# Gated cross-attention and quantised MLP block: proj's rounded rows added in pairs, a new order of work, bias additions behind the last transpose

## Chip, cores, metric

One Trainium2 chip, all 8 cores, each with its own four batches of 32 and its own copy of the weights. Nothing passes between cores. The metric is the device time of the slowest core in microseconds, median of the runs.

## Reference, cut to what matters

`x` is (32, 256, 512), `ctx` (32, 256, 512), `w_fc` (2048, 512), `w_proj` (512, 2048).

```
a   = gelu_tanh(layernorm(x) @ ctx.T) @ ctx          # per batch
x   = x + tanh(g_xattn) * a
h   = q(layernorm(x)) @ q(w_fc).T + b_fc             # q: blocks of 32 share an exponent, 3 mantissa bits
h   = gelu(h)                                        # exact
x   = x + tanh(g_ffn) * (q(h) @ q(w_proj).T + b_proj)
```

## The kernel before

Each engine runs a hand-written list of calls; a list is its engine's order, and semaphores join the lists. A core holds 1024 tokens as eight tiles of 128 (`m`), two to a batch.

**Attention.** `load_x`, `load_cols`, `load_rows` and `load_fc` are issued by SP in one list. VectorE takes statistics (`stats1`) and normalises tiles 0 to 3 (`norm1`), ScalarE tiles 4 to 7. TensorE transposes each tile (`turn("xn", m)`), ScalarE copies the transpose out of PSUM (`copy`), TensorE forms `scores` and `mix(m)`, VectorE adds the result to `x` (`residual1(m)`) and takes new statistics (`stats2`, `moments2`), which POOL turns into a scale (`rstd_2`) and ScalarE applies (`norm2`). Between these TensorE transposes the 16 tiles of `w_fc` (`turn("fc", t)`), rounding them by adding and taking off a magic number that VectorE makes of the weights' largest magnitudes (`fc_max`, `fc_magics`), which ScalarE prepares (`magnitudes_fc`). Transposes use two PSUM banks in turn, in the order of the table `TURNS`.

**Rounded tokens.** VectorE finds block maxima (`x_max`), steps (`x_steps`), integers (`x_int`) and rounded values (`x_rounded(b)`), batch by batch. SP then issues a DMA transpose of the batch (`turn_x(b)`, L235) into `xqT`. `fc(0, t)`, 16 of them, need batches 0 and 1 in `xqT`, `fc(1, t)` need batches 2 and 3: `fc(1, 0)` waits for the last two transposes.

**Proj weights.** `magnitudes_proj` and `proj_max`, `proj_other`, `proj_fill(half)` fill `projT` with a shift; POOL's `add_proj(c)` (L315) adds the raw weights to it by an accumulating DMA of 512 KB, which rounds them; `proj_rounded(half)` takes the shift off. In `block_sums` TensorE sums the 16 rounded rows of `projT` (L456, `minus16` as weights), and `weight_sums` keeps that sum in `wsum`. `take_off_shift` uses it to take the hidden shift out of a result.

**Hidden.** `gelu(g, t)` and `magnitudes(g, n)` on ScalarE, `hidden_max`, `hidden_shift(g)` on VectorE. For group 0 VectorE fills `hq` with the shift (`fill_with_shift`) and POOL's `add_hidden(1..3)` (L321) add the hidden values by DMA; `round_hidden` does the rest on VectorE. `project(g, n, m)` are the last matmuls: `project(0, n, m)` with `n` from 1 wait for `add_hidden(n)`.

**Bias.** `gate_bias` scales `b_proj` on POOL (L326), `add_bias(g)` adds it to `x` by an accumulating DMA of 1024 KB (L332). POOL's DMAs all go to the software queue q0; SP's, loads and transposes, to the hardware queue q1. Both share a core's 16 DMA engines.

Of the kernel before, what the change touches and what calls it, by code (L numbers as in the profile page):

```python
# [4 lines left out]
P = 128  # L5
F32 = mybir.dt.float32
BF16 = mybir.dt.bfloat16
# [44 lines left out]
TURNS = [("xn", 0), ("xn", 1), ("xn", 2), ("fc", 0), ("xn", 3), ("xn", 4), ("xn", 5), ("fc", 1), ("fc", 2),  # L52
# [10 lines left out]
def gated_block(nc, x_dram, cols_dram, rows_dram, g_xattn, g_ffn, fc_dram, b_fc, proj_dram, b_proj, out_dram):  # L63
    place = {}

    with ExitStack() as stack:
# [45 lines left out]
        y = sb_over("y", [P, GT, D], F32, "xqT")  # L112
        xq = sb("xq", [P, RING * MB, D], BF16)
# [56 lines left out]
        sums_ready, wsum_ready = sem("sums_ready"), sem("wsum_ready")  # L170
# [39 lines left out]
        def _(sp):  # L210
# [43 lines left out]
            load_cols(1)  # L254
            load_rows(1)
            load_x(3)
            load_fc(3)
            load_cols(2)
            load_rows(2)
            load_fc(4)  # L260
            load_cols(3)
            load_proj(0)
            load_proj(1)
            load_proj_bias()
            load_rows(3)
            load_proj(2)
            load_proj(3)
            turn_x(1)
            load_fc_bias()
            turn_x(0)  # L270
            turn_x(2)
            turn_x(3)
            store(0)
            store(2)
            store(3)
            store(1)
            store(4)
            store(5)
# [6 lines left out]
        def _(pool):  # L285
# [80 lines left out]
            add_bias(1)  # L366
            add_result(0)
            add_result(2)
            add_result(1)
# [3 lines left out]
        def _(pe):  # L373
# [118 lines left out]
            scores(0, 1)  # L492
            turn("fc", 0)
            mix(0)
            turn("xn", 3)
# [5 lines left out]
            turn("fc", 1)  # L501
            mix(2)
            turn("fc", 2)
            mix(3)
            turn("fc", 3)
            scores(2, 0)
            turn("xn", 6)
# [6 lines left out]
            turn("fc", 6)  # L514
            mix(4)
            turn("fc", 7)
            turn("fc", 8)
            mix(5)
            turn("fc", 9)
            turn("fc", 10)  # L520
            mix(6)
            turn("fc", 11)
            mix(7)
            turn("fc", 12)
            turn("fc", 13)
            turn("fc", 14)
# [19 lines left out]
            block_sums()  # L546
# [12 lines left out]
            fc(1, 14)  # L559
            project(0, 0, 3)  # L560
            project(0, 0, 0)
            fc(1, 15)
            project(0, 0, 1)
            project(0, 1, 3)
            project(0, 0, 2)
            project(0, 1, 0)
            project(0, 1, 2)
            project(0, 1, 1)
            project(0, 2, 3)
            take_off_shift(0, 3)  # L570
            project(0, 2, 2)
            project(0, 2, 0)
            project(0, 2, 1)
            take_off_shift(0, 1)
            take_off_shift(0, 0)
            project(0, 3, 0)
            take_off_shift(0, 2)
            project(0, 3, 2)
            project(0, 3, 1)
            take_off_shift(1, 1)  # L580
            take_off_shift(1, 3)
            project(1, 0, 3)
            take_off_shift(1, 2)
            take_off_shift(1, 0)
            project(1, 0, 0)
            project(1, 0, 1)
            project(0, 3, 3)
            project(1, 1, 0)
            project(1, 2, 0)
            project(1, 0, 2)  # L590
            project(1, 1, 3)
            project(1, 2, 3)
            project(1, 3, 0)
            project(1, 1, 2)
            project(1, 3, 3)
            project(1, 1, 1)
            project(1, 4, 3)
            project(1, 2, 2)
            project(1, 2, 1)
            project(1, 4, 0)  # L600
            project(1, 5, 3)
            project(1, 3, 2)
            project(1, 3, 1)
            project(1, 5, 0)
            project(1, 6, 0)
            project(1, 4, 1)
            project(1, 7, 0)
            project(1, 5, 1)
            project(1, 6, 1)
            project(1, 6, 3)  # L610
            project(1, 4, 2)
# [3 lines left out]
            project(1, 7, 2)  # L615
            project(1, 7, 3)

        @block.scalar
        def _(act):
# [83 lines left out]
            copy("xn", 2)  # L703
            magnitudes_fc(1)
            gelu1(0)
            norm1(4)
            copy("fc", 0)
            norm1(5)
            copy("xn", 3)
            magnitudes_fc(2)  # L710
            copy("xn", 4)
            copy("xn", 5)
            norm2(0)
            gelu1(1)
            norm2(1)
            copy("fc", 1)
            norm1(6)
            copy("fc", 2)
            norm1(7)
            magnitudes_fc(3)  # L720
            copy("fc", 3)
            copy("xn", 6)
            copy("xn", 7)
            magnitudes_fc(4)
            norm2(2)
            copy("fc", 4)
            norm2(3)
            gelu1(2)
            copy("fc", 5)
# [406 lines left out]
```

## Time and profile before

| | us |
|---|---|
| median of 3 runs | 137.46 (137.04 to 138.02) |
| profiled execution | 137.23 |
| its span, slowest core (core 3) | 135.4 |
| spans of all cores | 132.6 to 135.4 |
| busy on core 3: TensorE | 113.2 |
| VectorE | 91.0 |
| ScalarE | 80.3 |
| POOL | 26.2 |

The 1.83 us between the span and the profiled execution's time lie outside the instructions. TensorE is the busiest engine, and the times below are us from the span's start on core 3 unless another core is named.

### The profile page before, as it was taken

Reading aid. Unit: us, or ns where it says so; the run is one execution under the profiler, and the core shown is the slowest. Engines: PE = TensorE matmul, PEld = TensorE weight load, DVE = VectorE, ACT = ScalarE, POOL = GpSimd, SP = SyncE. Lnnn points to the kernel's source line nnn. Section 1 sums busy time; section 2 is a strip of 40 time slices with the busy share of each in tenths; the row PEclk is TensorE's granted clock in tenths of the full one; section 3 lists DMA queues with packets and bytes.
Section 4 is the critical chain, followed back from the end, with each engine's and each line's share of the span. In section 5 each row is a group of like instructions: output and inputs, shape, how many; then the busy total and the mean of one; then the engine's idle time right before and its main releaser. Section 6 shows DMA issues by size and latency. Waiting matters only on the chain.

```text
span 135.4 us, 1743 instructions; the slowest of 8 cores (132.6 to 135.4 us)
## 1 busy us (share of the span) xinstructions
PE 113.2 (84%) x618; PEld 66.1 (49%) x618; DVE 91.0 (67%) x170; ACT 80.3 (59%) x108; POOL 26.2 (19%) x51
## 2 busy tenths in 40 slices
PE   0157769999999999999997602999999999999990
PEld 0147654785798776595432200344444444444430
DVE  1376282889889999889999990029940689990242
ACT  4025564677788698989899960628899911420000
POOL 2043300142050500360750000000370000360000
PEclk9999977999999999999999975799999999999998
DMA  3999999999999999299999996000099999299434
GB/s 108 225 309 212 380 305 371 307 369 306 356 308 148 302 332 206 43 120 136 129 127 126 184 164 103 0 0 5 0 129 134 139 158 193 38 175 253 191 119 184
DMA packets 11341, 25.03 MB, mean 185 GB/s; under 512 B 5060, under 2 KB 5060, under 8 KB 10436
## 3 DMA queue, kind: packets, MB, share of 16 engines
q1 hardware_dynamic: 8688, 18.10, 45.8%
q0 software_dynamic: 2640, 6.82, 34.6%
q8 instruction: 5, 0.08, 0.2%
q14 instruction: 4, 0.03, 0.1%
q10 hardware_dynamic: 4, 0.00, 0.0%
HBM read 14.95 MB, written 2.10 MB: 126 GB/s over the span
## 4 chain that ended last, share of the span: by engine, by line
PE 65%; DMA 17%; DVE 10%; issue 2%; SPq 1%; ACT 1%; DVEq 0%
PE ps_o L430 11%; PE ps_o L481 10%; DMA fc_raw<-w_fc_dram 9%; DMA xqT<-xq 8%; PE ps_h L414 8%; PE ps_h L447 6%; PE ps_t L481 5%; PE ps_t L447 5%; PE ps_h L481 5%; PE ps_t L394 4%; DVE xmax L851 3%; PE ps_o L456 3%; PE ps_t L396 2%; PE ps_t L395 2%; DVE pabs L909 2%
## 5 line engine op out<-in xcount | busy, mean ns | idle before, releaser
L447 PE MATMUL ps_h<-xqT,fcT 128*128 128x512 bf16 x64 | 16.6, 403 | 8.4 <-issue 7.2
L394 PE MATMUL ps_t<-eye,fc_raw 128*128 128x128 f32 x64 | 15.6, 284 | 1.9 <-issue 1.9
L430 PE MATMUL ps_o<-ctx,act 128*128 128x512 f32 x32 | 16.5, 642 | 0.0
L666 ACT ACTIVATE habs<-hid 128x1024 bf16<-128x1024 bf16 x16 | 16.3, 1066 | 0.0
L414 PE MATMUL ps_h<-norm,ctx 128*128 128x256 f32 (+1 forms) x80 | 16.2, 352 | 0.0
L447 PE MATMUL ps_t<-xqT,fcT 128*128 128x512 bf16 x64 | 15.3, 379 | 0.0
L481 PE MATMUL ps_o<-projT,hq 128*128 128x512 bf16 x64 | 14.8, 379 | 0.0
L447 PEld LDWEIGHTS ps_h<-xqT,fcT 128*128 128x128 bf16 x64 | 6.3, 103 | 17.3 <-issue 11.4
L656 ACT ACTIVATE hid<-ps_h,fc_bias 128x512 f32<-128x512 f32 x16 | 10.7, 692 | 6.4 <-PE ps_h L447 6.4
L396 PE MATMUL ps_t<-minus,fcmagic 128*128 128x128 bf16 x64 | 14.3, 224 | 0.0
L395 PE MATMUL ps_t<-eye,fcmagic 128*128 128x128 bf16 x64 | 14.3, 223 | 0.0
L414 PEld LDWEIGHTS ps_h<-norm,ctx 128*128 128x128 f32 x80 | 13.0, 202 | 1.1 <-ACT norm L630 0.2
L656 ACT ACTIVATE hid<-ps_t,fc_bias 128x512 f32<-128x512 f32 x16 | 10.8, 691 | 3.2 <-PE ps_t L447 3.2
L988 DVE TENSOR_TENSOR hq<-hid,hshift 128x1024 bf16<-128x1024 f32 (+2 forms) x9 | 11.5, 1340 | 0.0
L630 ACT CAST fcT<-ps_t 128x512 bf16<-128x512 f32 x16 | 9.1, 581 | 3.5 <-PE ps_t L396 3.5
L394 PEld LDWEIGHTS ps_t<-eye,fc_raw 128*128 128x128 f32 x64 | 9.2, 144 | 3.6 <-issue 3.3
L885 DVE TENSOR_TENSOR fcabs<-fcabs 128x512 bf16<-128x512 bf16 (+5 forms) x25 | 8.0, 321 | 3.7 <-ACT fcabs L673 3.0
L447 PEld LDWEIGHTS ps_t<-xqT,fcT 128*128 128x128 bf16 x64 | 6.3, 98 | 7.5
L481 PEld LDWEIGHTS ps_o<-projT,hq 128*128 128x128 bf16 x64 | 6.3, 98 | 7.5
L673 ACT ACTIVATE fcabs<-fc_raw 128x2048 bf16<-128x2048 bf16 (+1 forms) x5 | 7.8, 1570 | 3.1 <-DMA fc_raw<-w_fc_dram 3.1
L630 ACT COPY norm<-ps_t 128x512 f32<-128x512 f32 x8 | 4.5, 580 | 8.5 <-PE ps_t L385 8.5
L827 DVE SCALAR_TENSOR_TENSOR x<-ps_o,gate,x 128x512 f32<-128x512 f32 x8 | 6.0, 749 | 4.7 <-PE ps_o L430 4.6
(87 smaller groups left out, 185.2 us busy)
## 6 DMA issues: line engine op xcount, KB each, us to landing
fc_raw<-w_fc_dram SPq DMA_DIRECT2D x3, 1024.0 KB, 21.0
x<-x_dram SPq DMA_DIRECT2D x4, 512.0 KB, 7.9
ctx<-cols_dram SPq DMA_DIRECT2D x4, 512.0 KB, 19.1
ctx<-rows_dram SPq DMA_DIRECT2D x4, 512.0 KB, 19.8
proj_front<-w_proj_dram SPq DMA_DIRECT2D x2, 1024.0 KB, 26.5
proj_tail<-w_proj_dram SPq DMA_DIRECT2D x2, 1024.0 KB, 28.0
x<-proj_bias POOLq DMA_DIRECT2D x2, 1024.0 KB, 15.2
out_dram<-x SPq DMA_DIRECT2D x8, 256.0 KB, 2.1
```

Source lines behind the costliest of these rows:

```text
L394: pe.matmul(out, fc_raw[:, n, k * P:(k + 1) * P], eye[:], is_transpose=True, start=True, stop=False)
L395: pe.matmul(out, magic, eye16[:], start=False, stop=False)
L396: mm = pe.matmul(out, magic, minus16[:], start=False, stop=True)
L414: mm = pe.matmul(ps_h[:, b % RING, c * S + tokens.start:c * S + tokens.stop], cols[:, b, k, c * P:(c + 1) * P], xnT[:, b % RING, k, tokens ...
L430: mm = pe.matmul(ps_o[:, m % (RING * MB), :], act1[:, b, c, (m % MB) * P:(m % MB + 1) * P], rows[:, b, c, :], start=(c == 0), stop=(c == F ...
L447: mm = pe.matmul(hidden_bank(t), fcT[:, t, k, :], xqT[:, GT * g:GT * (g + 1), k, :], start=(k == 0), stop=(k == KT - 1))
L481: mm = pe.matmul(result_bank(GT * g + m), hq[g][:, t, m * P:(m + 1) * P], projT[:, :, t, :], start=(g == 0 and t == 0), stop=(last and t = ...
L630: nc.scalar.copy(dst, src).then_inc(copied, 1)
L656: nc.scalar.activation(hid[g][:, t, :], hidden_bank(t), ACT.Gelu, bias=fc_bias[:, t:t + 1]).then_inc(gelu_done, 1)
L666: nc.scalar.activation(habs[:, c % RING, 2 * k:2 * k + 2, :], upper(hid[g][:, t:t + 2, :]), ACT.Abs).then_inc(habs_ready, 1)
L885: nc.vector.tensor_tensor(fcabs[:, t:end, :half], fcabs[:, t:end, :half], fcabs[:, t:end, half:2 * half], ALU.max).then_inc(fcmax_done, 1)
L988: nc.vector.tensor_tensor(hq[g][:, at, :], hid[g][:, at, :], hshift[g][:].unsqueeze(1).broadcast_to([P, at.stop - at.start, TOK]), ALU.add ...
```

## The change

Three things. `block_sums` gets 8 matmuls instead of 16: VectorE adds row `t` and row `t + 8` of `projT` into a new tile `pairs` (`add_pairs`), laid over `x2n`. `add_bias` also waits for the last transpose, `xqT_in[3]`. And the lists of all five engines are written in another order. The diff, cut to its core:

```diff
-TURNS = [("xn", 0), ("xn", 1), ("xn", 2), ("fc", 0), ("xn", 3), ("xn", 4), ("xn", 5), ("fc", 1), ("fc", 2),
+TURNS = [("xn", 0), ("xn", 1), ("xn", 2), ("xn", 3), ("fc", 0), ("fc", 1), ("xn", 4), ("xn", 5), ("fc", 2),
...
+        pairs = sb_over("pairs", [P, NC, HT // 2, DC], BF16, "x2n")
...
             load_cols(0)
+            load_fc(0)
+            load_rows(0)
             load_x(2)
-            load_fc(0)
             load_fc(1)
-            load_rows(0)
...
                 pool.wait_ge(x2n_ready, MT)
+                pool.wait_ge(xqT_in[B - 1], 16)
                 pool.dma_start(x[:, GT * g:GT * (g + 1), :], proj_bias[:].unsqueeze(1).broadcast_to([P, GT, D]),
...
             rstd_2(1)
+            rstd_2(2)
+            rstd_2(3)
             gate_bias()
+            add_proj(1)
             add_proj(0)
-            rstd_2(2)
-            add_proj(1)
             add_proj(2)
-            rstd_2(3)
             add_proj(3)
...
-                pe.wait_ge(proj_ready, 2)
+                pe.wait_ge(pairs_done, 2)
                 pe.wait_ge(x2_ready, MT)
-                for t in range(HT):
-                    mm = pe.matmul(ps_o[:, GT - 1, :], minus16[:], projT[:, :, t, :], start=(t == 0), stop=(t == HT - 1))
+                for t in range(HT // 2):
+                    mm = pe.matmul(ps_o[:, GT - 1, :], minus16[:], pairs[:, :, t, :], start=(t == 0), stop=(t == HT // 2 - 1))
...
             copy("xn", 0)
+            magnitudes_fc(0)
+            copy("xn", 1)
             act.wait_ge(spare_done, 1)
             load_table(ACT.Gelu_apprx_tanh)
-            copy("xn", 1)
-            magnitudes_fc(0)
             copy("xn", 2)
...
+            def add_pairs(half):
+
+                at = slice(2 * half, 2 * half + 2)
+                dve.wait_ge(proj_ready, half + 1)
+                dve.wait_ge(xint_done, B)
+                nc.vector.tensor_tensor(pairs[:, at], projT[:, at, :HT // 2], projT[:, at, HT // 2:], ALU.add).then_inc(pairs_done, 1)
```

On TensorE, in the last third, the weight sums (`ps_o<-projT,minus`) stood in front of `fc(1, 2)` (`ps_t<-xqT,fcT` is a call or two of `fc`):

```order
L447 MATMUL ps_h<-xqT,fcT 128x512 x8
L456 MATMUL ps_o<-projT,minus 128x512 x16
L447 MATMUL ps_t<-xqT,fcT 128x512 x8
L447 MATMUL ps_h<-xqT,fcT 128x512 x8
L447 MATMUL ps_t<-xqT,fcT 128x512 x8
```

They now stand ahead of `fc(1, 15)`, and read `pairs`:

```order
L449 MATMUL ps_h<-xqT,fcT 128x512 x8
L449 MATMUL ps_t<-xqT,fcT 128x512 x4
L458 MATMUL ps_o<-pairs,minus 128x512 x8
L449 MATMUL ps_t<-xqT,fcT 128x512 x4
L483 MATMUL ps_o<-projT,hq_53 128x512 x32
```

So the sums are half as long, and 13 calls of `fc` later. On VectorE, around the last batch's rounding (`xq`), the second half's fill of `projT` stood ahead of all of it. Before, from that fill on:

```order
L930 COPY projT<-pshift 128x4096
L832 BN_STATS bn<-x 128x6
L837 BN_AGGR mv<-bn 128x2 x2
L851 TENSOR_REDUCE xmax<-x2n 128x32
L842 TENSOR_SCALAR xexp<-xmax 128x32
L859 TENSOR_SCALAR xstep<-xexp 128x32
L861 TENSOR_SCALAR xinv<-xstep 128x32
L869 TENSOR_TENSOR xq<-x2n,xinv 128x1024
L851 TENSOR_REDUCE xmax<-x2n 128x32
L875 TENSOR_TENSOR xq<-xq,xstep 128x1024
```

Now, from the end of batch 2's rounding on:

```order
L877 TENSOR_TENSOR xq<-xq,xstep 128x1024
L844 TENSOR_SCALAR xexp<-xmax 128x32
L861 TENSOR_SCALAR xstep<-xexp 128x32
L863 TENSOR_SCALAR xinv<-xstep 128x32
L959 TENSOR_TENSOR hmax<-habs 128x1024
L871 TENSOR_TENSOR xq<-x2n,xinv 128x1024
L877 TENSOR_TENSOR xq<-xq,xstep 128x1024
L848 TENSOR_SCALAR pshift<-pexp 128x256
L932 COPY projT<-pshift 128x4096
L937 TENSOR_TENSOR projT<-projT,pshift 128x4096
```

The fill that releases `add_proj(2)` and `add_proj(3)` now comes right behind batch 3's rounding, which releases the last transpose. The first half's fill, likewise, moved from ahead of `residual1(6)` to behind `moments2(3)`. On ScalarE, at the program's start (`norm<-ps_t` is a `copy` of a transposed token tile, `fcabs<-fc_raw` the magnitudes of the first two `w_fc` tiles), before:

```order
L630 COPY norm<-ps_t 128x4x128
L690 ACT_TABLE_LOAD
L690 ACTIVATE spare<-power 128x1
L630 COPY norm<-ps_t 128x4x128
L673 ACTIVATE fcabs<-fc_raw 128x1024
```

and now:

```order
L632 COPY norm<-ps_t 128x4x128
L675 ACTIVATE fcabs<-fc_raw 128x1024
L632 COPY norm<-ps_t 128x4x128
L692 ACT_TABLE_LOAD
L692 ACTIVATE spare<-power 128x1
```

The magnitudes, which wait for a load, now stand ahead of the second copy and of the table load.

## Rows read from the trace of the kernel before

**Rows 1.** The page, part 2: the granted clock in 40 slices of the span
```profile
PEclk9999977999999999999999975799999999999998
```
**Rows 2.** Waits of TensorE: us in total, times, longest
```profile
PE ps_h L447 <- issue: 7.2, 1, 7.2
```
**Rows 3.** Chain that ended last: start us, us, what; core 3
```profile
19.84 2.80 PE ps_o L430 x4
...
23.07 1.72 PE ps_o L430 x4
...
71.42 11.50 DMA xqT<-xq
...
83.97 3.18 PE ps_h L447 x8
87.15 3.45 PE ps_o L456 x16
...
132.15 0.75 DVE x L995
```
**Rows 4.** Timeline of core 3, start of the program: start us, us, engine, line
```profile
11.71 1.29 DVE L809 BATCH_NORM_STATS2 bn<-x 128x6 f32<-128x512 f32 x2 [1.14 <-DMA x<-x_dram]
14.26 1.95 PE L414 MATMUL ps_h<-norm,ctx 128*128 128x128 f32 x16
15.00 1.06 ACT L673 ACTIVATE fcabs<-fc_raw 128x1024 bf16<-128x1024 bf16 x1 [3.07 <-DMA fc_raw<-w_fc_dram]
15.97 0.57 ACT L630 COPY norm<-ps_t 128x512 f32<-128x512 f32 x1
```
**Rows 5.** The same timeline, VectorE and TensorE in the middle
```profile
57.89 0.75 DVE L827 SCALAR_TENSOR_TENSOR x<-ps_o,gate,x 128x512 f32<-128x512 f32 x1 [0.92 <-PE ps_o L430]
61.30 1.89 PE L447 MATMUL ps_h<-xqT,fcT 128*128 128x512 bf16 x8
63.27 1.23 DVE L930 COPY projT<-pshift 128x4096 bf16<-128x4096 bf16 x1
73.19 0.69 DVE L875 TENSOR_TENSOR xq<-xq,xstep 128x1024 bf16<-128x1024 int16 x1
```
**Rows 6.** The same timeline, POOL and SP's first transpose
```profile
45.66 1.71 POOL L326 TENSOR_SCALAR proj_bias<-proj_bias,gate 128x512 f32<-128x512 f32 x1 [6.07 <-DMA proj_bias<-b_proj_dram]
47.94 1.61 SPq L235 DMA_TRANSPOSE xqT<-xq  x1
56.47 1.06 POOL L315 DMA_DIRECT2D projT<-proj_front  x1 [9.09 <-DVE projT L930]
67.46 0.91 POOL L315 DMA_DIRECT2D projT<-proj_tail  x1 [0.24 <-issue]
69.36 1.30 POOL L332 DMA_DIRECT2D x<-proj_bias  x1 [0.98 <-ACT x2n L644]
```
**Rows 7.** DMA issues, stretches 50-53, 66-69 and 69-71: KB, us to landing
```profile
xqT<-xq SPq DMA_TRANSPOSE x1, 5.0
projT<-proj_tail POOLq DMA_DIRECT2D x1, 512.0 KB, 7.7
x<-proj_bias POOLq DMA_DIRECT2D x1, 1024.0 KB, 12.7
```
**Rows 8.** DMA packets, MB, share: stretches 49.5-50, 59-60, 77-78 (q0, q1), 82-83
```profile
DMA packets 36, 0.18 MB, mean 350 GB/s; under 512 B 15, under 2 KB 15, under 8 KB 15
q0 software_dynamic: 34, 0.14, 106.6%
q0 software_dynamic: 84, 0.17, 93.9%
q1 hardware_dynamic: 85, 0.02, 17.0%
q1 hardware_dynamic: 946, 0.23, 131.4%
```
**Rows 9.** DMA engines' busy tenths in 40 slices of the stretch 56 to 59
```profile
DMA  0000000000000000000000000009988008999004
```

More of the change, by code:

```diff
@@ L262, in _ @@
             load_proj(0)
+            load_rows(2)
+            load_rows(3)
             load_proj(1)
-            load_proj_bias()
-            load_rows(3)
             load_proj(2)
             load_proj(3)
+            load_proj_bias()
+            turn_x(0)
             turn_x(1)
             load_fc_bias()
-            turn_x(0)
             turn_x(2)
             turn_x(3)
+            store(1)
             store(0)
@@ L275, in _ @@
             store(3)
-            store(1)
+            store(5)
             store(4)
-            store(5)
             store(6)
@@ L559, in _ @@
             fc(1, 14)
+            block_sums()
+            fc(1, 15)
+            project(0, 0, 2)
+            project(0, 1, 2)
+            project(0, 0, 0)
+            project(0, 1, 0)
             project(0, 0, 3)
-            project(0, 0, 0)
-            fc(1, 15)
+            project(0, 2, 0)
             project(0, 0, 1)
+            project(0, 1, 1)
+            take_off_shift(0, 0)
+            project(0, 2, 1)
+            project(0, 3, 0)
+            project(0, 2, 2)
+            take_off_shift(0, 1)
@@ L564, in _ @@
             project(0, 1, 3)
[L565 to L568, printed above, removed]
+            take_off_shift(0, 2)
+            project(0, 3, 1)
             project(0, 2, 3)
-            take_off_shift(0, 3)
[L571 to L581, printed above, removed]
+            take_off_shift(1, 0)
+            take_off_shift(1, 1)
+            project(0, 3, 2)
+            take_off_shift(1, 2)
+            take_off_shift(1, 3)
+            project(1, 0, 1)
+            project(1, 0, 0)
+            take_off_shift(0, 3)
+            project(1, 1, 0)
+            project(1, 1, 1)
+            project(1, 2, 1)
+            project(1, 0, 2)
@@ L582, in _ @@
             project(1, 0, 3)
[L583 to L586, printed above, removed]
             project(0, 3, 3)
-            project(1, 1, 0)
+            project(1, 1, 3)
+            project(1, 1, 2)
             project(1, 2, 0)
-            project(1, 0, 2)
-            project(1, 1, 3)
+            project(1, 3, 1)
+            project(1, 3, 0)
             project(1, 2, 3)
-            project(1, 3, 0)
-            project(1, 1, 2)
+            project(1, 4, 0)
@@ L595, in _ @@
             project(1, 3, 3)
-            project(1, 1, 1)
             project(1, 4, 3)
             project(1, 2, 2)
[L599 to L603, printed above, removed]
+            project(1, 4, 1)
             project(1, 5, 0)
             project(1, 6, 0)
-            project(1, 4, 1)
+            project(1, 5, 1)
+            project(1, 5, 3)
             project(1, 7, 0)
-            project(1, 5, 1)
+            project(1, 3, 2)
@@ L609, in _ @@
+            project(1, 4, 2)
             project(1, 6, 1)
-            project(1, 6, 3)
-            project(1, 4, 2)
             project(1, 5, 2)
@@ L615, in _ @@
             project(1, 7, 2)
+            project(1, 6, 3)
             project(1, 7, 3)
@@ L724, in _ @@
             magnitudes_fc(4)
+            gelu1(2)
+            copy("fc", 4)
             norm2(2)
-            copy("fc", 4)
             norm2(3)
-            gelu1(2)
             copy("fc", 5)
@@ L749, in _ @@
             gelu(0, 0)
+            norm2(6)
             gelu(0, 1)
             gelu(0, 2)
-            magnitudes(0, 0)
+            norm2(7)
             gelu(0, 3)
             gelu(0, 4)
-            norm2(6)
-            norm2(7)
+            magnitudes(0, 0)
             gelu(0, 5)
@@ L1019, in _ @@
             moments2(0)
+            stats1(4)
             fc_max(2)
-            stats1(4)
             fc_magics(2)
+            residual1(2)
             x_max(0)
-            residual1(2)
             x_steps(0)
+            residual1(3)
             stats2(2)
-            residual1(3)
             stats2(3)
+            moments2(1)
             x_int(0)
-            moments2(1)
             fc_max(3)
+            fc_magics(3)
+            fc_max(4)
+            fc_magics(4)
+            x_max(1)
+            x_steps(1)
             x_rounded(0)
-            fc_max(4)
-            x_max(1)
-            fc_magics(3)
-            x_steps(1)
             x_int(1)
-            fc_magics(4)
-            x_rounded(1)
             residual1(4)
             stats2(4)
+            x_rounded(1)
+            residual1(5)
+            stats2(5)
+            moments2(2)
             proj_max(0)
-            residual1(5)
             proj_other(0)
-            stats2(5)
-            proj_fill(0)
             residual1(6)
-            moments2(2)
+            stats2(6)
             residual1(7)
-            stats2(6)
-            proj_max(1)
-            proj_other(1)
-            proj_fill(1)
             stats2(7)
             moments2(3)
+            proj_fill(0)
             x_max(2)
+            proj_max(1)
             x_steps(2)
+            x_max(3)
+            proj_other(1)
             x_int(2)
-            x_max(3)
             x_rounded(2)
             x_steps(3)
+            hidden_max(0, 0)
             x_int(3)
             x_rounded(3)
+            proj_fill(1)
             proj_rounded(0)
-            hidden_max(0, 0)
-            proj_rounded(1)
             hidden_max(0, 1)
+            add_pairs(0)
             hidden_max(0, 2)
-            weight_sums()
             hidden_max(0, 3)
@@ L1072, in _ @@
             fill_with_shift()
+            proj_rounded(1)
+            add_pairs(1)
             round_hidden(0, 0)
+            weight_sums()
             hidden_max(1, 0)
```

88 lines of the change are left out of this document (43 added, 45 removed).

## The prediction

> **What bounds the kernel now.** I read the page's slices, then the chain of waits, then the timeline where the chain leaves TensorE, then the DMA queues. TensorE has no idle time from the first `w_fc` transposes until the second group of hidden matmuls, where it waits once, 7.2 us [rows 2], and again none until its last matmul ends. The chain names the holder of that wait: the third DMA transpose, issued at 71.42, which took 11.5 us [rows 3]; the fourth was issued behind batch 3's rounding, at 73.9 [rows 5], and TensorE went on at 83.97. Call that restart S. From S to the last matmul at 132.1 TensorE works through, and 3.25 us of result and store follow to the span's end at 135.4. The idle stretch also brought the granted clock down from 2.4 to 1.2 GHz [rows 1]: the first 8 matmuls took 3.18 us [rows 3], where 16 of `block_sums` then took 3.45, 0.216 each. So 1.45 us are lost to the clock. A time is S, plus 0.216 times the matmuls behind it, plus the clock's loss, plus 3.25; and 1.83 us lie outside the span (137.23 - 135.4). 137.23 is 0.23 below the runs' median, and I leave that difference alone.
>
> Why was the transpose slow? POOL had issued the last `add_proj` at 67.46 and the bias at 69.36 [rows 6]. q0 serves in order: that `add_proj` landed at 67.46 + 7.7 = 75.2, the bias at 69.36 + 12.7 = 82.1 [rows 7], so the bias ran for 6.9. In the stretch 77 to 78 the two queues moved 84 and 85 packets: one for one [rows 8]. With q0 empty, q1 moved 946, or 0.23 MB, in a microsecond. A transpose is 256x512 in bf16, 0.262 MB: some 1080 packets, 1.1 us at that rate and over 12 at 85 a microsecond.
>
> The Trainium skill (DMA: Bandwidth & Descriptors, Queues, rings and completion order) states that a DMA engine takes turns between the queues that have work, a packet at a time. By that rule the trace's 84 against 85 is the general case, and it speaks against this change as much as for it: whatever q0 holds will do what the bias did, so the sum below would become that of the second rival.
>
> **The change, part by part.**
>
> *Half the sums.* 16 matmuls become 8: 8 x 0.216 = 1.73 us less TensorE work. After S it has 64 matmuls of `fc`, 8 sums, 128 of `project`, 8 `take_off_shift`: 208 x 0.216 = 44.9 (before 216, 46.6, and with the clock's 1.45 it is the 48.1 of the trace). VectorE gains two additions of 128x2048 pairs. No row shows one; a copy of 128x4096 took 1.23 [rows 5], so 0.6 and 2.4 bound it, and I take 1.2, as two inputs make up for half the length. They stand behind the two `proj_rounded`; the sums now follow `fc(1, 14)`, 60 matmuls or 12.9 us behind S. I work VectorE's list to about S + 13 too, so this is hidden with nothing to spare: what the additions are later than that, up to 2.4, TensorE waits.
>
> *The start.* Call L the landing of the first `w_fc` piece, 15.00 before. It now takes the fourth place in SP's list, where x's third piece landed at 11.71 [rows 4]. Bounds are 11.7 and 15.0, and I take the middle, 13.3, as pieces can differ in pace. The second `copy` now waits for it: magnitudes 0.97, copy 0.57 [rows 4], then TensorE's transpose 0.5, `scores` 1.95, transpose 0.44 and the first `w_fc` tile 0.86: `mix(0)` starts at L + 5.3 = 18.6, not 19.84. One transpose (0.44) is then already done, and at full clock `mix(0)` costs 1.72, not 2.80 [rows 3]. From there TensorE was never idle to `fc(0, 0)` at 61.30 [rows 5]. So `fc(0, 0)` comes at E = 18.6 + (61.3 - 19.84 - 0.44 - 1.08) = 58.5, with 56.9 and 60.2 as bounds. The other loads stay ahead of their uses by my count of the bytes ahead of each, the tightest (`rows` of batch 2, behind one proj piece) by about 3 us.
>
> *The last batch's rounding.* `mix(7)` moved behind two more `w_fc` tiles (1.7): it ends at E - 1.7 = 56.8, before at 57.87. From it to the end of batch 3's rounding VectorE took 16.0 (57.89 to 73.88 [rows 5]). One fill of `projT` leaves that stretch and the other enters, and `stats2` and `hidden_max(0, 0)`, of like length, change places: 16.1. The last transpose is issued at T = 72.9, the third at 69.7. `hidden_max(0, 0)` waits for ScalarE's second `magnitudes`; I count that ready 0.7 to 1.4 us early.
>
> *The software queue.* The first half's fill ends at 59.9, POOL does `rstd_2(3)` and now `gate_bias`, 1.71 [rows 6], ahead of the `add_proj`s, and issues the first at 62.1. The first packets moved 1.56 after the issue (56.47; the 28th slice of 56 to 59 [rows 9]), and the four took from 58.0 to 75.2: 4.3 each, 8.6 a pair. The first pair runs from 63.7 to 72.3, clear of the last transpose. The second pair's fill follows T: 0.26 + 1.23, 0.3 to the issue, 1.56: q0 starts again at T + 3.35 = 76.25. The last transpose wants 1.6 to 2.1 us before its packets move (issued 47.94 [rows 6], 15 small packets between 49.5 and 50 [rows 8], though behind loads) and then 1.1: it is through at T + 2.7 to 3.2, just ahead. With 0.6 to land, S = 76.6. `fc(0, 15)` ends at E + 15.4 = 73.9, so TensorE waits 2.7, not 7.2. This race is won by 0.15 to 0.6 us only. No row shows a transpose alone; the shortest landing is 5.0 [rows 7], behind another one.
>
> *The bias.* It now waits for the last transpose and runs behind the second pair: 76.25 + 8.6 = 84.85, + 6.9 = 91.75. POOL's next are `add_hidden`, 512 KB like `add_proj`, 4.3 each: 96.05, 100.35, 104.65. TensorE wants the first at S + 44.9 - 28.5 = 93.0, up to 1.5 later if the clock falls, and waits for it. From (0, 1, 2) to (0, 2, 0) lie 3.5 us of work and then 3.7 to (0, 3, 0), less than 4.3, so it is held to each. So in the likeliest case q0 sets the end and covers the saved matmuls and the clock's loss. From `project(0, 3, 0)` 99 matmuls remain, 21.4.
>
> *Sum.* 104.65 + 21.4 + 3.25 + 1.83 = 131.1 us, 6.1 below its own time. Were q0 no bound: 76.6 + 44.9 + 3.25 + 1.83 = 126.6, or 128.0 with a clock's loss of 1.45.
>
> **Rivals.**
>
> 1. *q0 starts a little early and costs some of a transpose* (12%). An `add_proj` moves 34 packets a microsecond [rows 8], half a microsecond on each of 16 engines. Each packet per engine still unmoved when q0 starts costs 0.5 us. With 4 to 8 left S is 79 to 81, the bias goes 0 to 2 later with it, and the time is 132.5 to 135.
>
> 2. *The second pair takes the bias's place* (29%, besides the slower form below). The pair has 34 x 8.6 packets, 18 an engine, and the transpose 67. If over a quarter of it is left it ends behind the pair, with at most 0.8 us of its own: S = T + 3.35 + 8.6 + 0.8 + 0.6 = 86.3, later than 83.97 although E is earlier. Time: 86.3 + 44.9 + 1.45 + 3.25 + 1.83 = 137.7. The bias and hidden additions are then ready in time. For it: one for one at 77 to 78 [rows 8], and a landing of 5.0 [rows 7], by which the packets would be moving until T + 4.4. Against: that landing had another transpose ahead.
>
> 3. *Slower* (9%). The same capture at the same place, and TensorE idle for 12 us, not 7.2. If the clock then costs twice what it did, 2.9, the time is 139.1. It decides from a loss of 2.7 up, or from S = 87.5 at the old loss. Against: the clock came back soon after S [rows 1, 3], whatever the idle time.
>
> **How the numbers follow.** The likeliest is 131.1, with 50%. Its own range is 128.5 (L = 11.7, shorter additions) to 132.5. The whole range goes to 138.2, over rival 1 and most of rival 2, and leaves out under 2 in 10. About 1% is what a measurement here can tell from no change, so the bounds are 136.1 and 138.8. Faster: 50 + 12 and the 6 of rival 2 with an early start, 68%. Within: 23%. Slower: 9%.
>
> **What would show it.** Right: `mix(0)` near 18.6; `fc(0, 0)` near 58.5; the last transpose landing within 4 us of its issue; q0's next packets at T + 3.35 with no q1 packets beside them; TensorE's long wait down to about 3 us; short waits ahead of `project(0, 1, 2)`, and the sums at 1.73. Wrong: transpose packets and `add_proj` packets one for one behind T, and S near 86; the second copy held on the load beyond 15.0; a TensorE wait ahead of the sums on `pairs`.

## The result and the profile after

| | before | after |
|---|---|---|
| median, us | 137.69 (137.04 to 138.02, 4 runs) | 127.85 (127.61 to 128.18, 4 runs) |
| profiled execution | 137.23 | 127.61 |
| span, slowest core | 135.4 (core 3) | 125.8 (core 7) |
| spans of all cores | 132.6 to 135.4 | 124.9 to 125.8 |

The ratio is 0.929, with a 95% interval of 0.925 to 0.934: 9.8 us less. 131.1 was forecast, and 128.5 was the low end. TensorE's long wait went and q0 took over the end, as told; two terms of the sum, the start and q0's additions, were too long. Some executions of every kernel come out some per cent longer, mostly with a lower granted clock on one die; the medians and ratios here leave them out.

The granted clock of the page of after, beside [rows 1]:

```profile
PEclk9999999999999999999999976999999999999999
```

The dip at the start is gone; the one at the restart is there still. TensorE's waits of core 7, then of core 4, whose clock stayed at full level (us in total, times, longest), beside the 7.2 of [rows 2]:

```profile
core 7 of [0, 1, 2, 3, 4, 5, 6, 7], span 125.8 us
PE ps_h L449 <- ACT hid L658: 2.0, 1, 2.0
...
PE ps_o L483 <- DMA hq<-hid: 0.5, 1, 0.5
```

```profile
core 4 of [0, 1, 2, 3, 4, 5, 6, 7], span 124.9 us
PE ps_h L449 <- ACT hid L658: 2.4, 2, 1.9
...
PE ps_o L483 <- DMA hq<-hid: 1.5, 1, 1.5
```

The long wait ahead of `fc(1, 0)` is 2 us, not 7.2. A second wait is new, for the hidden rows that `add_hidden` brings: 0.5 us where the clock fell at the restart, 1.5 where it did not. The chain that ended last, core 7 (start us, us, what), beside [rows 3]:

```profile
2.11 9.95 DMA fc_raw<-w_fc_dram
...
17.05 1.77 PE ps_o L432 x4
...
84.83 11.70 DMA hq<-hid
96.58 2.76 PE ps_o L483 x12
```

Its last step starts at 122.00, with 3.8 us to the span's end. The chain now runs through q0's hidden additions and no longer through a transpose. The timeline of core 7 around the restart, beside [rows 5, 6]:

```profile
55.24 0.75 DVE L829 SCALAR_TENSOR_TENSOR x<-ps_o,gate,x 128x512 f32<-128x512 f32 x1 [0.36 <-PE ps_o L432]
68.06 4.18 SPq L236 DMA_TRANSPOSE xqT<-xq  x2
72.69 1.75 POOL L316 DMA_DIRECT2D projT<-proj_tail  x2 [10.77 <-DVE projT L932]
74.16 3.52 PE L449 MATMUL ps_h<-xqT,fcT 128*128 128x512 bf16 x8 [1.96 <-ACT hid L658]
74.66 1.31 POOL L334 DMA_DIRECT2D x<-proj_bias  x1 [0.22 <-issue]
```

DMA issues of core 7, from three short stretches (KB, us to landing), beside [rows 7]: the last transpose, the bias, and the first hidden addition.

```profile
xqT<-xq SPq DMA_TRANSPOSE x1, 3.0
```

```profile
x<-proj_bias POOLq DMA_DIRECT2D x1, 1024.0 KB, 14.9
```

```profile
hq<-hid POOLq DMA_DIRECT2D x1, 512.0 KB, 8.5
```

And q1's packets in the stretches 72 to 73 and 73 to 74, with none of q0, beside the 85 against 84 of [rows 8]:

```profile
q1 hardware_dynamic: 652, 0.17, 85.3%
```

```profile
q1 hardware_dynamic: 404, 0.10, 50.3%
```

The transpose has the DMA engines to itself and lands in 3.0 us where the third took 11.5 before. It was issued at 71.0 and its packets move from 72.15 on, 1.2 us later. q0 moves again from 74 on.

**One more reading.** What sets a core's end is best seen from two marks: the start of `residual1(7)` on VectorE, from which the last rounding follows without a gap, and the restart S at `fc(1, 0)`. Some rows of the timelines, in us:

| kernel, core | residual | S | S behind it | span | span behind the residual |
|---|---|---|---|---|---|
| before, 3 | 57.89 | 83.97 | 26.1 | 135.4 | 77.5 |
| before, 4 | 55.09 | 80.86 | 25.8 | 132.6 | 77.5 |
| before, 6 | 54.91 | 81.14 | 26.2 | 134.7 | 79.8 |
| after, 7 | 55.24 | 74.16 | 18.9 | 125.8 | 70.6 |
| after, 4 | 54.86 | 73.76 | 18.9 | 124.9 | 70.0 |

Over the eight cores the residual started at 54.7 to 57.9 before and at 54.8 to 55.7 after. Behind it the spans were 77.5 to 79.8 before and 70.0 to 70.6 after, so the change is worth 7.2 to 9.3 us there, core by core. The restart comes 7 us sooner on all; most of the spread between them is the clock's. Core 3 had lost 1.45 us to it, among the least; core 6 had lost 3.0, as its first 24 matmuls behind the restart took 8.1 us:

```profile
81.14 3.57 PE L447 MATMUL ps_h<-xqT,fcT 128*128 128x512 bf16 x8 [7.39 <-issue]
84.51 4.92 PE L456 MATMUL ps_o<-projT,minus 128*128 128x512 bf16 x16
```

Core 3 was the slowest because it started latest, but cores 1, 6 and 7 reached 134.7 with earlier starts, 0.7 less. So nearly all of the gain lies behind the residual. The forecast had read core 3 alone.

### The profile page after: what moved, and what is told of

Its sections match the earlier page's. It is cut to its first block, busy times and chain, and to the rows that moved or that the text cites. A ratio compares the mean times of both kernels' runs of the same rounds, so it can differ in the third digit from the quotient of the medians.

```text
span 125.8 us, 1731 instructions; the slowest of 8 cores (124.9 to 125.8 us)
## 1 busy us (share of the span) xinstructions
PE 111.5 (89%) x610; PEld 65.3 (52%) x610; DVE 93.1 (74%) x172; ACT 79.9 (64%) x108; POOL 28.2 (22%) x51
## 4 chain that ended last, share of the span: by engine, by line
PE 53%; DVE 19%; DMA 17%; ACT 3%; issue 3%; SPq 1%; POOL 0%; DVEq 0%
PE ps_o L432 11%; PE ps_h L416 10%; DMA hq<-hid 9%; DMA fc_raw<-w_fc_dram 8%; PE ps_o L483 8%; PE ps_t L483 6%; PE ps_h L483 5%; PE ps_t L396 5%; DVE xmax L853 3%; PE ps_t L397 2%; PE ps_t L398 2%; DVE pabs L911 2%; DVE xq L871 2%; DVE projT L937 2%; PE ps_t L387 2%
## 5 line engine op out<-in xcount | busy, mean ns | idle before, releaser
L416 PE MATMUL ps_h<-norm,ctx 128*128 128x256 f32 (+1 forms) x80 | 17.2, 370 | 0.6 <-ACT norm L632 0.6
L432 PE MATMUL ps_o<-ctx,act 128*128 128x512 f32 x32 | 15.5, 606 | 0.0
L396 PE MATMUL ps_t<-eye,fc_raw 128*128 128x128 f32 x64 | 15.0, 277 | 0.0
L416 PEld LDWEIGHTS ps_h<-norm,ctx 128*128 128x128 f32 x80 | 14.0, 219 | 1.8 <-ACT norm L632 0.8
L997 DVE TENSOR_TENSOR hq<-hid,hshift 128x1024 bf16<-128x1024 f32 (+2 forms) x9 | 11.5, 1337 | 0.0
L689 ACT ACTIVATE y<-ps_o,gate 128x512 f32<-128x512 f32 x4 | 2.8, 688 | 10.8 <-PE ps_o L483 10.8
L305 POOL TENSOR_SCALAR rstd<-mv 128x2 f32<-128x2 f32 x4 | 2.5, 631 | 29.1 <-DVE mv L839 29.1
```

What stands on the lines that cost most here:

```text
L396: pe.matmul(out, fc_raw[:, n, k * P:(k + 1) * P], eye[:], is_transpose=True, start=True, stop=False)
L416: mm = pe.matmul(ps_h[:, b % RING, c * S + tokens.start:c * S + tokens.stop], cols[:, b, k, c * P:(c + 1) * P], xnT[:, b % RING, k, tokens ...
L432: mm = pe.matmul(ps_o[:, m % (RING * MB), :], act1[:, b, c, (m % MB) * P:(m % MB + 1) * P], rows[:, b, c, :], start=(c == 0), stop=(c == F ...
L997: nc.vector.tensor_tensor(hq[g][:, at, :], hid[g][:, at, :], hshift[g][:].unsqueeze(1).broadcast_to([P, at.stop - at.start, TOK]), ALU.add ...
```

## Experiments

The kernel before ran beside each of four groups (1 to 4, 5 to 8, 9 to 12, the rest), at medians of 137.31, 137.05, 136.36 and 136.54, while the changed kernel gave 127.85, and 128.02 in the third group. Ratios of different groups therefore differ by up to 1%. Times that lie closer than 1% are not told apart by themselves; there the cores' marks decide.

**1. The wait taken out of the changed kernel.**

```diff
-                pool.wait_ge(xqT_in[B - 1], 16)
```

> The changed kernel without the wait of add_bias for the last transpose. Theory A (in the new order the wait does nothing: add_bias stands behind add_proj(3), which POOL issues at 73.6, when the last transpose, issued at 71.0, is within half a microsecond of landing): the same time, 127.4 to 128.4. Rival B (the wait is what keeps the bias off the transposes): the transposes take 10 us again, TensorE waits some 7 us, 132 or more.

Measured: 127.81 (127.72 to 128.61), ratio 0.927 (0.921 to 0.934). On core 3 the issue of the bias began 1.1 us behind the pair's, where it was 2.0 on core 7 of after, and the transposes landed in 3.2 and 3.1 us. In the new order the wait does nothing for the time: `add_bias(0)` stands behind `add_proj(3)`, whose fill now follows the last rounding.

**2. The wait alone, in the kernel before.**

```diff
                 pool.wait_ge(x2n_ready, MT)
+                pool.wait_ge(xqT_in[B - 1], 16)
```

> The kernel before with the wait alone. Theory A (the bias held the transposes, packet for packet): q0 is empty from 75.2, the two transposes move then and land near 78; TensorE restarts at 78 to 79 instead of 83.97 and loses less to the clock: 130.5 to 132.5. Rival B (the proj additions or the transposes themselves take as long): restart above 82, 135.5 to 137.5.

Measured: 128.91 (128.13 to 130.0), ratio 0.934 (0.926 to 0.943). That is 8.4 us less than the kernel before beside it, against 9.8 for the whole change, and more than theory A forecast. Core 0, the slowest:

```profile
core 0 of [0, 1, 2, 3, 4, 5, 6, 7], span 127.5 us
PE ps_h L448 <- issue: 0.8, 1, 0.8
```

```profile
77.70 1.30 POOL L333 DMA_DIRECT2D x<-proj_bias  x1 [9.64 <-DMA xqT<-xq]
```

The 7.2 are down to 0.8, and no core's clock falls at the restart: the first eight matmuls took 1.89 on all of them. Core 4 has its residual at 55.26, S at 75.25, a span of 125.7: 70.4 behind the residual. All eight took 69.9 to 70.6, as the changed kernel's 70.0 to 70.6. There is no wait for hidden rows. Cores 0 and 7 start late, residual at 57.58 and 56.95, where the changed kernel's latest was 55.7 and, run again, 56.0. So one line does the whole work behind the residual. The other orders can bring only the start of the slowest core; the medians are about 1 us apart, at the edge of what is told apart here.

**3 and 4. The second half's fill put early, so that `add_proj` runs beside the last transpose; then the same with `add_proj(2)` held.**

```diff
             x_rounded(2)
+            proj_fill(1)
             x_steps(3)
...
             x_rounded(3)
-            proj_fill(1)
```

> The changed kernel with proj_fill(1) right behind batch 2's rounding, so that the second pair of add_proj starts on q0 near 71.4, ahead of the last transpose (issued near 72.5). Theory A (one packet for one): the last transpose lands behind the pair, 8 to 10 us after its issue, restart near 82, 133 to 135. Rival B (VectorE's delay of 1.5 us is all): landing 3 us after the issue, restart near 76, 129 to 130.

Measured: 134.82 (134.29 to 135.29), ratio 0.978 (0.969 to 0.986). TensorE's wait on core 7, the pair's issue, and the piece of the chain:

```profile
PE ps_h L449 <- DMA xqT<-xq: 9.2, 1, 9.2
```

```profile
69.83 1.75 POOL L316 DMA_DIRECT2D projT<-proj_tail  x2 [7.80 <-DVE projT L932]
```

```profile
72.53 8.91 DMA xqT<-xq
```

The stretch 77 to 78:

```profile
q0 software_dynamic: 32, 0.13, 97.2%
q1 hardware_dynamic: 26, 0.01, 5.1%
```

Once q0 was dry, in 79 to 80, q1 moved 426. A, then, and the second rival, made to happen: the pair beside the last transpose does what the bias did. One for one is only part of it. The transpose was issued at 72.53, and q1 moved its first packet at 77.0, 4.5 us later, with q0 alone on the engines; in after that took 1.2. The kernel before shows the same on core 3, from 71.42 to 75.8. Why the first packet comes so late beside q0, no run here shows.

The held version adds a wait for `xqT_in[3]` ahead of `add_proj(2)`.

> The same, with add_proj(2) waiting for the last transpose. The transpose lands 3 us after its issue, restart near 75.7, 1.5 later than in the changed kernel. The pair starts on q0 near 77.2, 3.0 later. Theory A (q0's order of work sets the end: second pair, bias, hidden additions): 130.0 to 131.0, with a wait of 1.5 to 3 us ahead of project(0, 1 or 2). Rival C (TensorE's own work sets it): 129.0 to 129.7.

Measured: 131.81 (131.8 to 132.14), ratio 0.956 (0.948 to 0.963). The transposes landed in 3.2 and 3.1 again. The wait ahead of `project` is A's sign; the time is 0.8 above A's range:

```profile
core 5 of [0, 1, 2, 3, 4, 5, 6, 7], span 130.0 us
PE ps_h L450 <- DMA xqT<-xq: 3.3, 1, 3.3
PE ps_o L484 <- DMA hq<-hid: 2.1, 1, 2.1
```

Against core 7 of after the first wait is 1.3 us longer and the second 1.6; and behind the second the clock was at its lower level again, where 28 matmuls of `project` took 7.90 us instead of 6.46. The first eight behind the restart were 0.4 quicker. Together 3.9, for 3.8 more behind the residual. So q0, held too long, costs as well.

**5. Sixteen sums again, no pairs**, in the changed kernel.

```diff
-                for t in range(HT // 2):
+                for t in range(HT):
```

> The changed kernel with the sums as before: 16 matmuls over projT, no additions on VectorE. A (TensorE's own work sets the end): 1.73 us longer, 129.6. B (the hidden additions on q0 set it on the cores whose clock stays up, TensorE on the others): 0.3 to 1.2 longer on the slowest core, 128.1 to 129.1, and the waits for hidden rows of 1.4 us on the unthrottled cores shrink to none. I expect B, 128.6.

Measured: 128.5 (128.08 to 128.99), ratio 0.938 (0.934 to 0.943), 0.6 above the changed kernel and too close to tell by itself. The marks say B. The wait for hidden rows is gone from every core. The last matmul ended 66.6 to 66.7 us behind the residual on the cores whose clock stayed up at the restart, and 67.3 to 67.4 on the others; with pairs it was 66.6 to 66.7 on all eight. Of the 1.73 us that TensorE saves nothing arrives in the one case and about 0.7 in the other; q0 covers the rest, as forecast.

**6. The loads in the order of before**, in the changed kernel.

```diff
-            load_fc(0)
-            load_rows(0)
             load_x(2)
+            load_fc(0)
             load_fc(1)
-            load_cols(1)
+            load_rows(0)
             load_fc(2)
-            load_x(3)
+            load_cols(1)
             load_rows(1)
+            load_x(3)
```

> The changed kernel with SP's first eight loads in the order of before (x's third piece ahead of the first piece of w_fc, rows 0 behind the second piece). The first piece of w_fc then lands at 14.5 to 15.0, not 12.06, and since ScalarE's second copy now waits for it, mix(0) starts 2.4 to 3 us later. A (the start is passed on to the end): the whole kernel comes 2 to 3 us later, 129.9 to 130.9. C (something later, q0 or VectorE, absorbs it): within 0.7 of 127.85. I expect A, 130.2.

Measured: 132.73 (131.22 to 133.0), ratio 0.965 (0.957 to 0.973). A, and 2.5 us more than its 130.2. The first piece of `w_fc` landed at 13.7, not 14.5 to 15. Core 4 had `mix(0)` at 18.57 (the changed kernel: 16.4 to 17.4), its residual at 56.92 and a span of 127.1, against 54.86 and 124.9 in after: 2.1 us late at the residual and 2.2 at the end. Core 3, the slowest with 129.7, had 16 matmuls of `scores` at the lower clock level besides, behind a wait of 2.9 us:

```profile
13.70 1.06 ACT fcabs L675
15.28 3.78 PE ps_h L416 x16
```

On core 4 the same 16 took 2.05 behind a wait of 1.2. The mean clock of core 3 was 0.961, and the slowest core of each other run had 0.961 to 0.974; that they lost the further 2 us in the same place is likely and not shown.

**7. Both bias additions behind the hidden additions**, in the changed kernel; run twice.

```diff
-            add_bias(0)
             add_hidden(1)
             add_hidden(2)
             add_hidden(3)
+            add_bias(0)
             add_bias(1)
...
-                if m == 0:
+                if m == 1:
                     pool.wait_ge(bias_in, 32)
```

The last two lines belong to `add_result`: the first one in POOL's list, `add_result(1)`, must now wait for both bias additions.

> The changed kernel with POOL's three hidden additions ahead of both bias additions. B (q0 sets the end where TensorE's clock stays up): the hidden rows land 6 to 7 us earlier (about 86, 90 and 94 against 92.8, 96.5 and 100.2), no TensorE wait for them is left, and the slowest core comes 0.3 to 1.4 us earlier, 126.4 to 127.5; the first result's addition may wait for the bias, without holding TensorE. A (the clock's loss on the slow cores is the bound, not q0): 127.5 to 128. C (bias now too late for the first result rows, and their stores pile up at the end): 128.5 to 130. I expect 127.2.

> a_bias_last once more, beside the others on the same chip. B gave 127.28 against 127.8 to 128.0 of the changed kernel; I expect 127.1 to 127.5 again, 0.5 below a_gelu_first.

Measured: 127.28 (126.9 to 127.57), ratio 0.929 (0.925 to 0.933), and 127.58 (127.45 to 127.8), ratio 0.934 (0.931 to 0.937), against 127.85 and 128.02. All four medians order the same way, by 0.3 to 0.7 us, under the 1% that tells a difference; the marks agree, with 69.1 to 69.9 behind the residual on all cores. There is no wait for hidden rows, which is B. But a part of C is there too. Where the clock fell at the restart the last matmul came 1.0 us sooner, and that arrived. Where it stayed up the last matmul came 1.7 sooner and only 0.7 arrived, as the stretch behind it grew from 3.4 to 3.7 us to 4.3 to 5.0. POOL waited for the bias before it could add the results, on core 4:

```profile
110.11 3.53 POOL L342 DMA_DIRECT2D x<-y  x4 [20.48 <-DMA x<-proj_bias]
```

In after those additions were issued from 105.0 to 110.4; here the stores pile up at the end.

**8. Wait and pairs in the kernel before**, sums behind `fc(1, 7)`, pairs ahead of `hidden_max(0, 2)` and `(0, 3)`.

> The kernel before with two things alone: POOL's bias addition waits for the last transpose, and the sums are halved by two additions on VectorE (8 matmuls, behind fc(1, 7), so that the pairs are there in time); all other orders stay. A (the wait gives 8.6 us and the pairs their 1.73 on top, the other orders give nothing): 127.2. B (the start of before, whose first w_fc piece lands 2 to 3 us later, is felt): 128.2 to 129.2, and the orders of the change are worth 0.4 to 1.4 us. I expect 127.6.

Measured: 129.83 (128.57 to 130.41), ratio 0.947 (0.940 to 0.954): above A and B. It is too close to the wait alone (128.91) to tell by the time, but behind the residual all eight cores took 71.1 to 71.5, against 69.9 to 70.6 in experiment 2, with 1.73 less on TensorE. Core 4:

```profile
core 4 of [0, 1, 2, 3, 4, 5, 6, 7], span 126.8 us
...
PE ps_o L483 <- DVE hq L997: 0.9, 1, 0.9
PE ps_o L483 <- DMA hq<-hid: 0.8, 1, 0.8
...
PE ps_t L449 <- ACT hid L658: 0.5, 1, 0.5
```

TensorE waits for VectorE's hidden rounding. The two additions of 1.22 us stand in VectorE's list ahead of it, but they are not what made it late: VectorE then stood idle, for the sums.

```profile
85.09 0.69 DVE L949 CAST wsum<-ps_o 128x512 bf16<-128x512 f32 x1 [2.21 <-PE ps_o L458]
```

`weight_sums` stands ahead of the hidden shift here, and the sums came behind `fc(1, 7)` instead of `fc(1, 1)`. Without these 2.2 us the shift would have begun 27.3 us behind the residual, as in experiment 2 (27.4); it began at 30.1. The changed kernel has `weight_sums` behind `round_hidden(0, 0)`.

**9. The pairs alone in the kernel before.**

> The kernel before with the halved sums alone (8 matmuls on pairs added by VectorE, sums in their old place behind fc(1, 1), no wait for the bias, all orders as before). A (TensorE works through from the restart to the end, so each matmul saved counts): 1.7 us less, 135.8. B (the additions put 2.4 us into VectorE's list ahead of the hidden rounding, and TensorE or q0 waits for that): 0 to 1 us less, 136.5 to 137.5. Since TensorE comes 7 us late here and VectorE is ahead of it, I expect A.

Measured: 135.16 (134.04 to 135.65), ratio 0.989 (0.984 to 0.995), 1.2 us less, with a wait of 6.7 to 7.3 in place. The interval takes in A's 1.7 and B's 0.7 to 1. The traces speak for A: behind the restart no core's TensorE waits for VectorE or q0, and VectorE stood idle for 6.2 us on core 4 until the sums were there.

**10. The changed kernel again**, beside 11 and 12. 

> The changed kernel as it is, once more, so that the next two have it beside them on the same chip: 127.4 to 128.3.

Measured: 128.02 (127.76 to 128.69), ratio 0.939 (0.934 to 0.944).

**11 and 12. The last rounding sooner**: `proj_other(1)` and `hidden_max(0, 0)` behind `x_rounded(3)`, `gate_bias` behind the first pair of `add_proj`; and the same with the bias last.

> The changed kernel with batch 3's rounding sooner: VectorE does proj_other(1) and hidden_max(0, 0), 1.3 us, behind x_rounded(3) and not ahead of it, and POOL gate_bias behind the first pair of add_proj. Both theories: the last transposes are issued 1.3 us earlier behind the residual of tile 7, the first add_proj pair still clears them, and TensorE's wait ahead of fc(1, 0) falls from 2.0 to about 0.7, perhaps without the clock's loss on some cores. A (TensorE sets the end): 1.3 to 2 us less, 126.0 to 126.6. B (q0's hidden additions set it): TensorE gives the gain back at project(0, 1, 0) and project(0, 2, 0), where the wait for hidden rows grows to 1.4 to 2.8 us on all cores, 127.2 to 127.8. I expect B, 127.5.

> The same two moves, and POOL's hidden additions ahead of the bias additions as in a_bias_last. A and B both: no wait for hidden rows, and the rounding's 1.3 us now reach the end, 125.6 to 126.6. C (VectorE's hidden rounding or the first pair of add_proj beside the transposes is next): 127 to 128. I expect 126.1, which would be less than either kernel.

Measured: 128.72 (128.31 to 129.0) and 129.06 (128.69 to 129.6), ratios 0.944 and 0.946. Neither is faster, where 127.5 and 126.1 were expected. Behind the residual the cores took 70.4 to 70.9 (the changed kernel beside it 70.0 to 70.2) and 70.8 to 71.2 (experiment 7: 69.1 to 69.9), so both lost, for a reason that no theory held. The timeline of `a_sooner`, core 5:

```profile
61.03 3.46 DVE L911 TENSOR_TENSOR pabs<-pabs 128x2048 bf16<-128x2048 bf16 x4
62.04 1.84 POOL L327 TENSOR_SCALAR proj_bias<-proj_bias,gate 128x512 f32<-128x512 f32 x1
```

```profile
74.39 1.06 ACT L668 ACTIVATE habs<-hid 128x1024 bf16<-128x1024 bf16 x1 [2.33 <-DVE hmax L959]
```

ScalarE's `magnitudes` take a buffer from a ring of two that `hidden_max(0, 0)` frees; moved back, it held ScalarE for 2.33 us, and with it the banks for `fc`. TensorE's wait grew from 2.0 to 2.9. And `gate_bias` fell beside VectorE's maxima, which both paid for (below).

**13 to 15. The same question without that mistake.** `gelu(0, 10)` and `gelu(0, 12)` ahead of some `magnitudes`; then `proj_other(1)` alone behind `x_rounded(3)` as well; then the bias last as well.

```diff
             gelu(0, 9)
-            magnitudes(0, 2)
             gelu(0, 10)
-            magnitudes(0, 3)
+            magnitudes(0, 2)
             gelu(0, 11)
-            magnitudes(0, 4)
             gelu(0, 12)
+            magnitudes(0, 3)
+            magnitudes(0, 4)
             magnitudes(0, 5)
```

> The changed kernel with ScalarE's list around hidden(0, 12) turned: gelu(0, 10) and gelu(0, 12) go ahead of magnitudes(0, 2) and (0, 3) to (0, 4). In the changed kernel TensorE's last wait of 2.0 us ends at 74.16, the last transpose lands near 74.0 and ScalarE's gelu(0, 12), whose bank fc(1, 0) takes, ends at 74.09. T (the transpose alone holds fc(1, 0)): the waits of 0.3 and 0.5 ahead of fc(0, 14) and fc(0, 15) go, the last wait grows by as much, and the restart and the time stay, 127.7 to 128.2. S (ScalarE holds it, the transpose is there earlier than read): the restart comes 0.5 to 2 us sooner. I expect T, since the two fall within 0.1 us of each other.

> The same, and VectorE's proj_other(1), 0.72 us, behind x_rounded(3), not ahead of it; hidden_max(0, 0) and POOL's gate_bias stay where the changed kernel has them. The transposes are issued 0.7 us sooner behind the residual of tile 7 and TensorE restarts 0.7 sooner (18.2 us behind that residual, not 18.9). A (TensorE sets the end): 0.7 less, 127.2. B (q0's hidden additions set it on the cores whose clock stays up, and cover half of it on the others): the wait for hidden rows grows by 0.7 and the time stays within 0.3 of the changed kernel, 127.6 to 128.0. I expect B.

> The same with POOL's hidden additions ahead of the bias additions. With q0 no longer the bound the 0.7 us reach the end under A and B alike: 0.7 below a_bias_last of the same chip, about 126.6. C (something behind, such as VectorE's hidden rounding, absorbs it): as a_bias_last, 127.3.

Measured: 128.47 (128.25 to 129.5), 128.57 (128.14 to 128.98) and 127.69 (127.28 to 128.24); ratios 0.942, 0.941 and 0.934, each within 0.004. The first two lie above their ranges of 127.7 to 128.2 and 127.6 to 128.0. The cores tell more than the times, since two cores of the first started late (residual at 56.7 and 57.2), long before the lines that were turned. First `a_gelu_first` on core 2, with its residual at 55.24 as in core 7 of after; then `a_other_late` on core 6:

```profile
core 2 of [0, 1, 2, 3, 4, 5, 6, 7], span 125.3 us
...
PE ps_h L449 <- issue: 2.9, 1, 2.9
PE ps_o L483 <- DMA hq<-hid: 0.6, 1, 0.6
```

```profile
core 6 of [0, 1, 2, 3, 4, 5, 6, 7], span 125.6 us
...
PE ps_h L449 <- issue: 2.0, 1, 2.0
PE ps_o L483 <- DMA hq<-hid: 1.8, 1, 1.8
PE ps_h L449 <- ACT hid L658: 1.3, 2, 0.8
```

In the first TensorE comes 0.9 sooner, waits 0.9 longer, and restarts at the same 74.16: 18.9 behind the residual. So the transpose holds `fc(1, 0)`, as T said, although the profile puts that wait in after down to ScalarE, which ends within 0.1 us of it. In the second S is 18.1 behind the residual, 0.8 sooner; the wait for hidden rows is then 1.8 us on all eight cores, and the span is 70.4 to 70.9 behind the residual: nothing gained, B. In the third, without q0, S is again 18.1 behind the residual, yet the spans are 69.3 to 70.1 behind it, no less than in experiment 7: C held, in two forms. On the three cores whose clock stayed up at the restart, core 4 among them, two waits of 0.8 and 0.5 for ScalarE's `gelu` follow, where experiment 7 had one of 0.5, and the last matmul came no sooner (65.0 to 65.1 behind the residual against 64.9 to 65.0). There ScalarE is the next bound. On the other five it came about 0.6 sooner (65.0 to 65.1 against 65.4 to 65.7), and the stretch of stores behind it was 4.3 to 5.0 instead of 3.6 to 4.2.

## Why the prediction missed, step by step

**What held.** One engine's idle stretch was the gain. The transposes are clear of q0 and q0 starts again just behind them (the pair's packets from 74 on; the last transpose landed at 74.0): the race that was to be won by 0.15 to 0.6 us was won. VectorE's additions took 1.22 each (1.2 forecast), the eight sums 1.73, and TensorE never waited for `pairs`. The last batch took 15.8 from the residual to the last transpose (16.1 forecast). q0 held TensorE's `project(0, n, m)` behind the restart, and covered the clock's loss. On core 7 the first eight matmuls took 3.52 us against 1.89 on core 4; it waited 0.5 for hidden rows where core 4 waited 1.5, and not at all for ScalarE where core 4 waited another 0.5. The last matmul ended 66.6 to 66.7 us behind the residual on all eight cores. With q0 out of the way (experiment 7) it came sooner on all of them. Rivals 1 and 3 did not happen: no packet of q0 met the last transpose of core 7.

**The step that failed, first term: the start.** L was taken as the middle, 13.3, of 11.7 and 15.0. It came at 12.07, 11.56 to 12.56 over the cores, and `mix(0)` at 17.05, not 18.6. That is 1.2 us of L and 0.4 behind it, and put `fc(0, 0)` at 56.85 where 58.5 was forecast, at the bound named as lowest. Experiment 6, on its core 4, shows a late start handed on to the end in full. The last transpose came at T = 71.0, not 72.9.

**The step that failed, second term: q0's additions.** From T q0's chain was to take 31.75 (72.9 to 104.65); it took 29.25 (71.0 to 100.25). The second pair landed at 83.0, 8.8 behind q0's new start (8.6 forecast), the bias 6.6 later (6.9). The three hidden additions were priced at 4.3 each, 12.9, and took 3.2, 3.7 and 3.7, 10.6: this is where the term went wrong. The 4.3 came from four `add_proj` between the first packet at 58.0 and the last landing at 75.2. That stretch holds two things that an addition in an unbroken row does not pay again. One is the time from the last packets to the landing, 1.2 us there and paid once. The other is 0.6 us in which q0 stood empty, around 65.6 to 66.2, until POOL had issued the third. The transposes were no part of it, since q1 moved no packet in it. The second pair of after, alone on the engines, shows the same: 4.4 each from first packet to landing, but its packets ended near 81.5, which is 3.7 each.

**The sum.** 131.1, less 1.9 for T, less 2.5 for q0, plus 0.6 for a longer tail (3.8 against 3.25), is 127.3; 0.3 to the measured 127.6 is left over. The range's low end let the start fall to 11.7 and the additions shorten, but not both in full.

**What the sum never priced.** It put every part of the change into one sum and gave the wait no price of its own. Experiments 1 and 2 show that the wait alone in the old order brings 8.4 us, and that the new order makes its gain without the wait. Either suffices. Of the 1.73 us of sums about 0.7 at most was left in the changed kernel (experiment 5), and nothing in experiment 8, where VectorE waited for the sums.

**A reading.** The prediction says that TensorE waits once behind the first `w_fc` transposes. On core 3 it also waited 1.1 us in all for ScalarE, within the first group of hidden matmuls. The forecast used measured stretches that contain these waits, so its sum is unharmed.

**Rivals.** Rival 2 was worked out at 137.7 for a capture by the pair; made to happen it gave 134.8, with a wait of 9.2. Its mechanism is real, and its packet count (32 against 26) is near the one for one of [rows 8]; 29% was the chance that the race is lost. The Trainium skill (DMA: Bandwidth & Descriptors, Queues, rings and completion order) says that a DMA engine takes turns between its queues, a packet at a time. Experiment 3 agrees with it from 77.0 on; the 4.5 us before the transpose's first packet come on top.

## What to carry to other kernels

When an accumulating DMA of a software queue and a small-packet DMA of a hardware queue are due together, hold the software one behind the other with one wait, and try that alone before reordering anything. Price one transfer of an unbroken row by the time that its packets take, and charge the delay from last packet to landing once per row. Read all eight cores before setting a baseline: here the slowest core had started latest and was among those that lost least to the clock, so its rows understated what the idle stretch cost the others. A saved stretch of work on the busiest engine counts only as far as the next wait behind it; look for that one before pricing it. Here it was q0, and behind q0 ScalarE on some cores and the stores at the end on the others.

## What the runs showed of the hardware

- A 256x512 transpose in bf16 with the DMA engines to itself landed in 3.0 to 3.2 us; beside q0's `add_proj` in 8.9, beside the last `add_proj` and the bias in 11.5. Its first packet moved 1.2 us after the issue when alone, and 4.4 to 4.5 us after it in both other cases.
- Accumulating DMAs of 512 KB in an unbroken row on q0 moved packets for 3.7 us each. The hidden additions landed 3.7 apart, the second pair of `add_proj` 4.1; it landed 1.5 us behind its last packets, the last `add_proj` of before 1.2.
- The same `gate_bias` on POOL took 0.69 us when VectorE was in a reduction, and 1.84 beside its two-input maxima, four of which took 3.46 us instead of 2.73. The Trainium skill (GPSIMD Engine Reference, Specifications) has the two engines contend for SBUF where a VectorE instruction has two SBUF inputs; the rows agree.
- The clock at the restart: after an idle stretch of 0.8 to 1.2 us (experiment 2) it fell on no core; after 2 us (after) on four of eight (cores 0, 3, 6, 7); after 2.9 on five (`a_gelu_first`), or on four at once and the other four within 3 us (`a_sooner`); after 7 us (before) on all eight, with a loss of 1.4 to 3.0 us. What decides between cores with the same stretch stays open.
